# A context bank that moves among the score banks, and chunk 3 ahead of the first score step

**Trace summary.** How to read it: one execution, slowest core, us unless ns; L and a number is a source line. 1 busy time by engine, 2 the same in 40 slices (tenths; PEclk the granted TensorE clock), 3 DMA queues, 4 the chain that set the end, 5 groups by cost and what they waited for, 6 DMA issues and landing times.

```text
span 845.7 us, 17851 instructions
## 1 busy us (share of the span) xinstructions
PE 808.8 (96%) x7076; PEld 279.8 (33%) x7076; DVE 749.9 (89%) x913; ACT 687.4 (81%) x1258; POOL 187.6 (22%) x197
## 2 busy tenths in 40 slices
PE   8968999999999999999999999999999999989998
PEld 6523543222222222222222222222222233346665
DVE  7948788999999999999999999999999964798976
ACT  4733349999999999999999999999999988855762
POOL 3624662000110010001001000100010011387666
PEclk9989999999999999999999999999999999999999
DMA  4164120123041222304122330403132020111000
GB/s 140 49 137 102 54 60 26 25 50 69 15 102 29 51 51 63 65 19 96 33 52 51 63 66 16 97 13 74 42 73 45 9 79 26 42 47 41 25 26 26
DMA packets 38028, 45.43 MB, mean 54 GB/s; under 512 B 14580, under 2 KB 27124, under 8 KB 36408
## 3 DMA queue, kind: packets, MB, share of 16 engines
q1 hardware_dynamic: 37080, 42.51, 21.9%
q10 hardware_dynamic: 864, 1.77, 0.6%
HBM read 26.15 MB, written 13.63 MB: 47 GB/s over the span
## 4 chain that ended last, share of the span: by engine, by line
PE 67%; DVE 20%; SPq 4%; ACT 3%; POOL 2%; issue 2%; DMA 1%; POOLq 0%; DVEq 0%; ACTq 0%
PE ps L1357 28%; PE ps L1343 25%; DVE negmax L993 12%; PE ps L1186 5%; PE ps L1320 3%; PE ps L1198 2%; ACT probs L859 2%; PE ps L1457 2%; SPq L418 1%; DVE probs L939 1%; POOL arena L345 1%; DMA q_far<-arena 1%; POOL arena L648 1%; DVE arena L1109 1%; PE ps L1287 1%
## 5 line engine op out<-in xcount | busy, mean ns | idle before, releaser
L993 DVE TENSOR_REDUCE negmax<-ps 128x1 f32<-128x1024 f32 x512 | 587.3, 1214 | 45.1 <-PE ps L1320 44.9
L859 ACT ACTIVATE probs<-ps 128x512 f32<-128x512 f32 x1024 | 549.5, 595 | 35.0 <-PE ps L1343 12.7
L1357 PE MATMUL ps<-probs,v_st 128*32 128x256 f32 x4096 | 327.0, 391 | 10.5 <-ACT probs L859 10.4
L1343 PE MATMUL ps<-qb,kb 50*128 50x512 bf16 x1024 | 310.8, 381 | 0.2
L1320 PE MATMUL ps<-ka,qa 48*128 48x512 bf16 x980 | 300.5, 382 | 7.1 <-DMA ka<-k_far 4.9
L1357 PEld LDWEIGHTS ps<-probs,v_st 128*32 128x32 f32 x4096 | 80.7, 108 | 225.4 <-ACT probs L859 214.2
L1343 PEld LDWEIGHTS ps<-qb,kb 50*128 50x128 bf16 x1024 | 63.3, 93 | 211.7 <-ACT probs L859 193.2
L356 POOL CAST nm_parts<-nm_turned 128x32 bf16<-128x32 f32 x30 | 6.9, 229 | 480.9 <-DVE nm_turned L1002 480.9
L1186 PE MATMUL ps<-xnT,wT 128*128 128x512 f32 x192 | 93.8, 612 | 3.8 <-ACT arena L751 3.3
L648 POOL TENSOR_TENSOR arena<-arena 128x512 f32<-128x512 f32 x48 | 63.9, 1340 | 51.5 <-ACT arena L753 51.5
L1320 PEld LDWEIGHTS ps<-ka,qa 48*128 48x128 bf16 x980 | 57.7, 93 | 35.2 <-issue 17.1
(11 more groups left out here) (110 smaller groups left out, 438.3 us busy)
## 6 DMA issues: line engine op xcount, KB each, us to landing
qa<-q_near SPq DMA_DIRECT2D x16, 256.0 KB, 4.2
qb<-q_near SPq DMA_DIRECT2D x16, 256.0 KB, 4.4
v_st<-arena SPq DMA_DIRECT2D x16, 256.0 KB, 4.0
qb<-nm_parts SPq DMA_DIRECT2D x256, 1.0 KB, 1.7
c_scr<-ctx_raw SPq DMA_DIRECT2D x16, 256.0 KB, 2.0
xres<-_attn_hidden_states_dram SPq DMA_DIRECT2D x8, 256.0 KB, 7.3
q_near<-arena SPq DMA_DIRECT2D x32, 64.0 KB
q_far<-arena SPq DMA_DIRECT2D x32, 64.0 KB
```

What stands on the lines that cost most here:

```text
L859: nc.scalar.activation(probs[:, g % 2, k, :], ps[:, b_bank(g, k), :], ACT.Exp).then_inc(exp_done, 1)
L993: nc.vector.tensor_reduce(negmax[:, par, h // (HPG // 2), h % (HPG // 2), tt:tt + 1], ps[:, slot:slot + 2, :], AX.XY, ALU.max, negate=True ...
L1343: nc.tensor.matmul(ps[:, b_bank(g, k), :], kb[rows, par, kt * P:(kt + 1) * P], qb[rows, par, 4 * slot + k, :], start=True, stop=True).then ...
L1357: last = nc.tensor.matmul(ps[32 * q:32 * q + 32, 7, cols], v_st[:, par, kt, slot, :], probs[:, g % 2, q, cols], start=(u_g == 0 and half = ...
```

**Timings so far.**

| what | before |
|---|---|
| median of three runs | 844.78 us |
| the profiled execution, its own time | 847.51 us |
| its span | 845.7 us |
| TensorE (PE) busy | 808.8 us, 96% |
| VectorE (DVE) busy | 749.9 us, 89% |
| ScalarE (ACT) busy | 687.4 us, 81% |
| GpSimd (POOL) busy | 187.6 us, 22% |
| maxima, L993 on DVE, 512 of them | 587.3 us, 1214 ns each |
| exponentials, L859 on ACT, 1024 of them | 549.5 us, 595 ns each |
| context copies, L845 on ACT, 16 of them | 586 ns each |
| mean granted TensorE clock | 0.992 of full |

**Task.**

```python
xn = _layernorm(x)
q = (xn @ Wq.T + bq) * SCALING          # 16 heads of 8
k = xn @ Wk.T                           # one head for all
v = xn @ Wv.T + bv
scores = jnp.einsum('bthd,bsd->bhts', q, k)
probs = jax.nn.softmax(scores, axis=-1)
ctx = jnp.einsum('bhts,bsd->bthd', probs, v)
attn = ctx @ Wo.T + bo
h = jax.nn.silu(xn @ wg.T) * (xn @ wu.T)
x = x + attn + h @ wd.T
# ... the second layer, with its own norm, attention and network
```

**Patch.** The context of a unit no longer has a fixed bank. `order_a` lays out the A steps with one half group left empty in the second group of each unit after the first (before: in the last group of each unit). At ten of these 15 places the context goes to one bank of the next A step's pair, and that pair takes the old context bank in its place; there the old context is copied ahead of the second group's exponentials rather than ahead of the first group's last one, and the new context's first product waits for a maximum rather than for that copy. At the other five (units 3, 6, 9, 12 and 15) bank and copy stay as they were. The exponentials' tiles go from banks 4 to 6 into banks 5 to 7.

Ahead of the loop, the queries of chunks 2 to 7 and the gates of chunk 3 come ahead of the first A step, so that 44 pieces rather than 55 are interleaved with the 44 A steps. Both key stores of batch 0 come ahead of the first loads; the store of chunk 0's second half of heads goes from SyncE's queue to ScalarE's, and that of chunk 1 comes ahead of the second loads. The split of chunk 2 on VectorE comes ahead of the first maximum, and the first part of chunk 3's split on ScalarE comes behind that chunk's last gate.

Left out of the diff: further renumberings of banks, and `store_q` at its old place.

```diff
@@ -292,11 +292,41 @@
             for b in range(B):
                 body(b)
 
+        def order_a():
+
+            slots, ctx_bank = [[2, 3], [0, 1]], [CTX_BANK]
+            steps, pair, moved = [], {}, {}
+            for a in range(START_A):
+                pair[a] = tuple(slots[a % 2])
+            a = START_A
+            for n in range(UNITS * GROUPS):
+                steps.append([None, None])
+                for half in range(2):
+                    u, at = divmod(n, GROUPS)
+                    if u and (at, half) == (1, 0):
+                        lo, hi = slots[a % 2]
+                        old = ctx_bank[-1]
+                        if abs(old - hi) == 1 and a < ALL_A:
+                            ctx_bank.append(lo)
+                            slots[a % 2], moved[u] = sorted((old, hi)), a
+                        elif abs(old - lo) == 1 and a < ALL_A:
+                            ctx_bank.append(hi)
+                            slots[a % 2], moved[u] = sorted((old, lo)), a
+                        else:
+                            ctx_bank.append(old)
+                    elif a < ALL_A:
+                        pair[a] = tuple(slots[a % 2])
+                        steps[n][half] = a
+                        a += 1
+            assert a == ALL_A and ctx_bank[-1] == LAST_CTX, ctx_bank
+            return steps, pair, ctx_bank, moved
+
+        a_order, a_banks, ctx_bank, moved = order_a()
+        old_ctx = {moved[u]: u for u in moved}
+
         def a_steps(n):
 
-            def upto(m):
-                return min(ALL_A, START_A + 2 * m - m // GROUPS)
-            return range(upto(n), upto(n + 1))
+            return [a for a in a_order[n] if a is not None]
 
         def head_and_tile(step):
 
...
@@ -394,6 +424,16 @@
                 subtract(dst, a, b, ALU.subtract).then_inc(k_split[n], 1)
 
 
+        def store_q(eng, c, g):
+
+            b, tc = divmod(c, 2)
+            rows = slice(HPG * HD * g, HPG * HD * (g + 1))
+            eng.wait_ge(q_step, 4 * c + 4)
+            u = 2 * (HG * b + g) + tc
+            for scr, j, m in ((q_near, 0, 0), (q_near, 1, 1), (q_far, 0, 0), (q_far, 1, 2)):
+                dst = scr[:, j, u, :, :].rearrange("d h t -> h d t")
+                eng.dma_start(dst, q_parts[rows, tc, m, :]).then_inc(q_stored[tc][g], 16)
+
         @block.sync
         def _(sp):
             for c in range(NC):
...
@@ -506,20 +536,19 @@
                 sp.dma_start(kb[PROWS:PROWS + MROWS, par, :], ones_row[:, :]).then_inc(kb_ones, 16)
 
             sp.wait_ge(k_split[0], 4)
-            store_k(0, 0, k_stored[0])
-            store_q(0, 0)
-            sp.wait_ge(k_stored[0], 32)
+            for g in range(HG):
+                store_k(0, g, k_stored[0])
+            store_q(sp, 0, 0)
+            sp.wait_ge(k_stored[0], 32 * HG)
             sp.wait_ge(kb_ones, 32)
             sp.wait_ge(q_stored[0][0], 64)
             load_a(0, 0)
             load_b(0, 0)
-            store_q(1, 0)
-            store_k(0, 1, k_stored[0])
+            for g in range(HG):
+                store_q(sp, 1, g)
             sp.wait_ge(q_stored[1][0], 64)
             load_a(0, 1)
             load_b(0, 1)
-            for c in range(2):
-                store_q(c, 1)
             sp.wait_ge(v_ones, 3)
             sp.wait_ge(v_all_ready, 8)
             for par in range(2):
@@ -530,18 +559,17 @@
                     store_k(b, g, k_stored[1])
             for c in range(2, 4):
                 for g in range(HG):
-                    store_q(c, g)
+                    store_q(sp, c, g)
             load_m(0, 0, 0)
             for c in range(4, STORED_FIRST):
                 for g in range(HG):
-                    store_q(c, g)
+                    store_q(sp, c, g)
             load_m(0, 0, 1)
-            sp.wait_ge(k_stored[0], 32 * HG)
             sp.wait_ge(q_stored[0][1], 64)
             load_a(1, 0)
             for c in range(STORED_FIRST, NC):
                 for g in range(HG):
-                    store_q(c, g)
+                    store_q(sp, c, g)
             sp.wait_ge(k_stored[1], 32 * (B - 1) * HG)
             for tc in range(2):
                 for g in range(HG):
...
@@ -804,6 +832,7 @@
                 take_xnT0(c)
             take_kv(1)
             split_k(act, 1, 0)
+            store_q(act, 0, 1)
             act.wait_ge(k_stored[0], 32 * HG)
             for c in range(EARLY, NC):
                 take_q(c)
@@ -813,8 +842,10 @@
             for c in range(SPLIT_FROM, NC):
                 for k in range(BLK):
                     silu_and_up(0, BLK * c + k, (BLK * c + k) % (2 * BLK), silu0, up0)
-                    if k == 0:
+                    if k == 0 and c > SPLIT_FROM:
                         split_q(act, c, 0)
+                if c == SPLIT_FROM:
+                    split_q(act, c, 0)
                 split_q(act, c, 2)
                 take_y0(c - 1)
 
@@ -842,7 +873,7 @@
                 u = 2 * i + par
                 act.wait_ge(pv_done, GROUPS * (u + 1))
                 wait(act, ctx_stored[par], 16 * i)
-                nc.scalar.copy(ctx_raw[:, par, :], ps[:, 7, :]).then_inc(ctx_taken, 1)
+                nc.scalar.copy(ctx_raw[:, par, :], ps[:, ctx_bank[u], :]).then_inc(ctx_taken, 1)
 
             def exps(i):
                 for g in range(2 * GROUPS):
@@ -850,11 +881,12 @@
                     wait(act, pv_done, n - 1)
                     if is_first(i) and g == 1:
                         take_y0(NC - 1)
+                    u, u_g = divmod(n, GROUPS)
+                    if u_g == 1 and u in moved:
+                        take_ctx(*divmod(u - 1, 2))
                     for k in range(4):
-                        if k == 3 and g == 0 and not is_first(i):
-                            take_ctx(i - 1, 1)
-                        if k == 3 and g == GROUPS:
-                            take_ctx(i, 0)
+                        if u and (u_g, k) == (0, 3) and u not in moved:
+                            take_ctx(*divmod(u - 1, 2))
                         act.wait_ge(b_scores, 4 * n + k + 1)
                         nc.scalar.activation(probs[:, g % 2, k, :], ps[:, b_bank(g, k), :],
                                              ACT.Exp).then_inc(exp_done, 1)
...
@@ -989,8 +1021,8 @@
                 par, s = divmod(pos, A_STEPS)
                 h, tt = head_and_tile(s)
                 dve.wait_ge(a_scores, a + 1)
-                slot = 2 * (pos % 2)
-                nc.vector.tensor_reduce(negmax[:, par, h // (HPG // 2), h % (HPG // 2), tt:tt + 1], ps[:, slot:slot + 2, :], AX.XY,
+                lo, hi = a_banks[a]
+                nc.vector.tensor_reduce(negmax[:, par, h // (HPG // 2), h % (HPG // 2), tt:tt + 1], ps[:, lo:hi + 1, :], AX.XY,
                                         ALU.max, negate=True).then_inc(max_taken, 1)
 
             def turn_max(j):
@@ -1002,13 +1034,12 @@
                 nc.vector.transpose(nm_turned[:, par, part, :], negmax[:, par, part, :, :].rearrange("p h t -> p (h t)")
                                     ).then_inc(negmax_turned, 1)
 
+            for c in range(EARLY, SPLIT_FROM):
+                for step in range(4):
+                    split_q(dve, c, step)
             dve.wait_ge(negmax_zero, 1)
             for a in range(START_A):
                 max_step(a)
-                if a == SPLIT_AT:
-                    for c in range(EARLY, SPLIT_FROM):
-                        for step in range(4):
-                            split_q(dve, c, step)
                 if a and a % HALF_A == 0:
                     j = a // HALF_A - 1
                     turn_max(j)
...
@@ -1217,24 +1248,14 @@
                 for h in range(2):
                     for n in range(4):
                         k = 4 * h + n
-                        last = turn(ps[:, 4 + h, n * P:(n + 1) * P], kvT[:, k * P:(k + 1) * P])
+                        last = turn(ps[:, 5 + h, n * P:(n + 1) * P], kvT[:, k * P:(k + 1) * P])
                     last.then_inc(v_turned, 1)
 
             def piece0(m):
 
-                if m < NC - EARLY - 1:
-                    c = m + EARLY + 1
-                    if c in (3, 4):
-                        pe.wait_ge(v_all_ready, 4 * (c - 2))
-                    wait(pe, q_f32, c - 2 if c > 4 else 0)
-                    project_q(c)
-                    return
-                m -= NC - EARLY - 1
-                c, r = divmod(m, 2 * BLK + TPC)
+                c, r = divmod(m + 2 * BLK, 2 * BLK + TPC)
                 c += SPLIT_FROM
                 if r < 2 * BLK:
-                    if m == 0:
-                        pe.wait_ge(q_f32, NC)
                     n = 2 * BLK * c + r
                     gate_or_up(0, n, n % (4 * BLK), xnT[:, c * CH:(c + 1) * CH])
                 else:
@@ -1272,7 +1293,13 @@
             for t in range(TPC):
                 down0(1, t)
             turn_v()
-            project_q(EARLY)
+            for c in range(EARLY, NC):
+                if c in (3, 4):
```

(47 more changed lines are left out.)

**After the run.** New time over old: 0.9939, so faster.

The kernel with the change took 841.16 us (median of eight runs, 838.99 to 842.79), against 846.3 us for eight runs of the kernel before. The ratio is 0.9939, with a 95% interval of 0.9922 to 0.9955: the change makes the kernel 5.1 us faster.

A forecast was written before the change was run, and what follows sets the result against it. Ahead of the loop SyncE's queue was taken to bound the kernel; in the loop ScalarE and VectorE were nearly matched, with losses at unit ends. 844.8 - 2.5 (front) - 3.5 (loop) = 838.8 us, range 832 to 845 us.

The forecast's parts named there:

- What bounds the front: Ahead of the main loop: SyncE's queue, not TensorE, sets the waits; chunk 2's stores land some 5 us sooner.
- Ahead of the loop that leaves about 2.5 us: Before the main loop: most of the lead is lost to TensorE's longer wait and later A steps, leaving 2.5 us gain.
- eight more A steps: Ahead of the loop, behind chunk 2's late stores: some eight more A steps cost TensorE about 0.33 us each, 2.6 us together.
- 3.5 us in the loop: Main loop, at unit ends: 2.8 us from ScalarE's wait before the copy, plus 0.7 us from its waits for scores.
- ScalarE's wait before the copy: Main loop: ScalarE's wait for the last product, 0.28 us each, goes at ten of 15 boundaries, 2.8 us.
- The five other boundaries: Main loop: the five of 15 unit boundaries outside the ten that gain stay about as they are.
- The strongest way to the other side: First stage: 44 maxima, held by late stores, end VectorE about 3 us later; loop regains nothing: 848 us; slower overall 0.09.

**Why the prediction was right, though its terms were not.**

The forecast was 838.8 us, 6.0 us faster, made of 2.5 us ahead of the main loop and 3.5 us in it. Measured were 841.16 us and 5.1 us. The main cause of the gain is the moving context bank: with the change's loop and the old front the kernel took 839.79 us against 846.78 us before, with the change's front and the old loop 847.51 us, and with the whole change but for the moving bank 847.94 us. The forecast gave the front 2.5 us too much and the loop 2.4 us too little, so that the sum came near is luck.

- **What bounds the front.** The forecast said that SyncE's queue sets it, through the stores of chunk 2's queries, for which ScalarE must wait before it splits chunk 4. That was right. ScalarE went on from that wait at 78.93 us rather than 83.13 us, 4.2 us sooner where about 5 us were forecast, and TensorE stood for longer behind it, as forecast: 10.5 us rather than 1.6 us. With those stores issued ahead of the key stores the kernel took 831.20 us.
- **"Ahead of the loop that leaves about 2.5 us".** This step failed: the loop's first product came at 132.79 us, against 132.90 us before, and the front alone brought nothing. From the end of ScalarE's wait to that product went 53.9 us rather than 49.8 us, so 4.1 us of the 4.2 us were given back. The forecast counted eight more A steps in that stretch at 0.33 us each, 2.6 us, and its count was about right: 10 maxima were done at the end of the wait rather than 17, so there were seven more. But the price was too low. A step takes 0.32 us, and each of the seven also came between pieces that had run on without one: two pairs of gates together took 1.91 us, apart 1.05 us each. So a step cost 0.51 us, and seven 3.6 us. And the forecast left out the clock. After 10.5 us of idle TensorE ran at half clock past 85 us: a pair of gates took 2.08 us, two sets of six products 1.58 us each and three A steps 0.54 us each, together 3.1 us more than at full clock (1.05, 0.86 and 0.32 us). Before, the same pieces lost 1.6 us there, mostly two sets at 1.55 and 1.52 us. That is 1.5 us more. Against it, 0.9 us in which TensorE had stood for a maximum (until 113.72 us) did not come again. The sum, 4.2 us, makes up the 4.1 us.
- **3.5 us in the loop.** The place was right and the size was not: it gave 5.9 us, from 558.5 to 552.6 us between the first copy and the last. The forecast priced ScalarE's wait before the copy, 0.28 us at ten boundaries, and little else. Even that price was a mean over 16 waits that holds one of 1.2 us, behind the last unit; at the other 15 the wait was 0.22 us. And the maxima on VectorE run back to back between boundaries, and VectorE's idle time tells the cost: 20.4 us before and 14.5 us after, from 134 to 700 us. TensorE stood 0.67 us at every boundary for an exponential that the copy had pushed back, and the next A step stood behind it; at the ten boundaries where the bank moves, that is gone. Two of every three boundaries move, and three units took 109.8 us (from 168.55 to 278.32 us) rather than 110.9 us (from 168.45 to 279.39 us), so each of the two among them is worth 0.6 us.
- **The five other boundaries** were to stay as they are. With the empty half group in its new place and no bank moved the kernel took 847.94 us, so they did.
- **The strongest way to the other side**, VectorE ending the front about 3 us later, did not come about: the loop's first product came 0.1 us sooner than before, and the loop gave back 5.9 us.

A later copy needs a second bank by the program alone: the next unit's first product starts a new sum, and in the same bank it would overwrite a context that has not been copied out. The Trainium skill (PSUM — Partial Sum Buffer, PSUM bank collisions raise a hardware error) adds that one engine may not write a bank's partitions while another reads them. No run here shows such a collision; in the trace with the change the product runs inside the copy, from 205.10 us in a copy from 204.85 to 205.44 us, in another bank. A moving bank with the empty half group in its old place was not tried, so it is not shown that the new place is needed for the gain.

**What to carry to other kernels.**

When an accumulator is read out between units, price the stall at the engine that sets the pace, not at the one that does the copy: 0.22 us of ScalarE's wait went with 0.67 us of TensorE and 0.6 us of the unit. A second bank for it can be borrowed from a ring of tiles that has an empty step anyway. And when work is pulled ahead, look at the queue that must serve its next stage: ten microseconds of lead were lost here to twelve key stores that stood ahead of eight query stores, and their order alone brought them back.

**What the runs showed of the hardware that was not expected.**

With TensorE idle for 10.5 us the granted clock went to 0.50, and it stayed there from 73 us to 86 us, so it was still at half for over 6 us after TensorE had started again at 79.57 us. Three kernels with the same front did not agree on that time. With the loop of before, TensorE started again at 80.50 us after 11.5 us of idle, and the stretch from 85 to 90 us was at 1.00. With the change it was at 0.87. With the change but no bank moved, TensorE started at 79.48 us after 10.6 us of idle, that stretch was at 0.50 and the next five us at 0.81. TensorE was busy all through these stretches. The first product of the loop came at 132.57, 132.79 and 135.34 us in the three. So a front that holds such a stall is not to be judged by one execution.

In the kernel before, the only stretch of 5 us between 60 and 100 us with a clock under 1.00 was that from 85 to 90 us, at 0.66. There the clock fell while TensorE was at work: it had stood 1.6 us until 83.78 us, then ran a pair of gates at full clock (1.12 us), and from 86 to 88 us the clock was 0.50. What made it fall at that moment is not shown.
